# First stage: deviations seven tiles at a time, and edge features gathered and split in the mixing stage by VectorE

### What does this kernel compute?

```python
xn = _layernorm(x)                                  # (x - mean) / sqrt(var + 1e-5)
# edge attention (8 heads of 32)
h = xn @ W.T
enc = relu(edge_attr @ edge_W.T + edge_b)           # edge_attr: 3 numbers an edge
alpha = h[src].a_src + h[dst].a_dst + sum(enc * h[dst])
out = segment_sum(h[src] * segment_softmax(leaky_relu(alpha), dst), dst)
# mixing: linear attention of second order over all nodes, with q, k, v from xn
x = x + out + mix(xn)
x = x + experts(_layernorm(x))
```

### What does the change do?

In the first stage SP now loads two batches of x, then the weights, the third batch, the biases, and the last four batches. DVE measures 14 tiles before the loop and the others in it, one a tile, 14 tiles ahead. The deviations are computed in seven batches of seven tiles (`variance` on DVE, five instructions; `root` on ACT, with the epsilon as its bias; `settle` on DVE, two instructions), two of them before the loop. Five tiles are normalised before `tcol_i` is computed. The pieces of index work hung on tiles come four tiles later. The gather, the split and the store of the edge features leave the stage, from POOL, ACT and DVE.

In the mixing stage POOL issues one gather of features ahead of row groups 0, 6, ... 42; DVE does the three casts and two subtractions of batch b at the ends of units 3b + 2, 3b + 3 and 3b + 4; SP stores the parts of batch b behind row group 8 + 6b, after waiting for the third cast. `tcol_i` is kept for it. The ring of the gathered rows now lies in the memory of `x_all`, which the stage doesn't use.

```diff
@@ stage_start, SP
-                for b in range(NX):
+                def load_x(b):
                     sp.dma_start(x_all[:, b * XB:(b + 1) * XB, :], ins["x"][:, b * XB:(b + 1) * XB, :]).then_inc(x_in[b], 16)
+                load_x(0)
+                load_x(1)
                 sp.dma_start(w_nat[:], ins["w_nat"]).then_inc(fold_in, 16)
...
+                load_x(2)
                 sp.dma_start(b_all[:, 0:2 * C], ins["b_qkv"][0:2 * C].unsqueeze(0)).then_inc(bias_in, 16)
...
+                for b in range(3, NX):
+                    load_x(b)
@@ stage_start, POOL
-                def features(b):
-                    wait(pool, f_split[2], b - FR + 1)
-                    pool.indirect_dma_start(out=feats[0:SP, b % FR, :], out_offset=None, in_=ins["edge_f"], in_offset=at(b)).then_inc(f_in[b % FR], 16)
-                def keep_parts(b):
-                    pool.wait_ge(f_split[2], b + 1)
-                    steps_of = scr["step_parts"].rearrange("(p u) r (q e) -> u q p r e", u=2, q=4)[b // 4, b % 4]
-                    pool.dma_start(steps_of, f_parts[0:SP, b % 4]).then_inc(f_stored[b % 4], 16)
...
@@ stage_start, ACT
+                def root(b):
+                    act.wait_ge(var_made, b + 1)
+                    A.activation(t1[:, batch(b)], var[:, batch(b)], ACT.Sqrt, bias=eps[:, 0:1]).then_inc(std_made, 1)
-                    for part in range(3):
-                        for b in splits(i, part):
-                            split(b, part)
@@ stage_start, DVE
+                def variance(b):
+                    q = batch(b)
+                    dve.wait_ge(stats_made, (b + 1) * XB)
+                    V.tensor_tensor(t0[:, q], stats[:, q, 1], stats[:, q, 4], ALU.subtract)
+                    V.tensor_tensor(t2[:, q], stats[:, q, 2], stats[:, q, 5], ALU.add)
+                    link(V.tensor_tensor(total[:, q], stats[:, q, 1], stats[:, q, 4], ALU.add))
+                    link(V.scalar_tensor_tensor(out=t0[:, q], in0=t0[:, q], scalar=0.25, in1=t0[:, q], op0=ALU.mult, op1=ALU.mult))
+                    V.scalar_tensor_tensor(out=var[:, q], in0=t2[:, q], scalar=1.0 / C, in1=t0[:, q], op0=ALU.mult, op1=ALU.add).then_inc(var_made, 1)
+                def settle(b):
+                    q = batch(b)
+                    dve.wait_ge(std_made, b + 1)
+                    link(V.reciprocal(keep["rstd"][:, q], t1[:, q]))
+                    link(V.scalar_tensor_tensor(out=keep["nmr"][:, q], in0=total[:, q], scalar=-0.5, in1=keep["rstd"][:, q], op0=ALU.mult, op1=ALU.mult))
...
                 for i in range(NT + 4):
-                    if i + R - 1 < NT:
-                        normalise(i + R - 1)
+                    n_ = i + R - 1
+                    if n_ < NT:
+                        if n_ % XB == 0 and n_ // XB > 1:
+                            settle(n_ // XB)
+                        normalise(n_)
+                    if i + 2 * XB < NT:
+                        measure(i + 2 * XB)
+                        if i % XB == XB - 1:
+                            variance(i // XB + 2)
@@ stage_mix, SP
+                    if q >= 8 and q % 6 == 2 and (q - 8) // 6 < BATCHES:
+                        b = (q - 8) // 6
+                        sp.wait_ge(ef_cast, 3 * (b + 1))
+                        steps_of = scr["step_parts"].rearrange("(p u) r (q e) -> u q p r e", u=2, q=4)[b // 4, b % 4]
+                        sp.dma_start(steps_of, e_parts[0:SP, b % 2]).then_inc(ef_stored[b % 2], 16)
@@ stage_mix, POOL
+                def features(b):
+                    wait(pool, ef_cast, 3 * (b - 1))
+                    pool.indirect_dma_start(out=ef[0:SP, b % 2, :], out_offset=None, in_=ins["edge_f"],
+                                            in_offset=bass.IndirectOffsetOnAxis(ap=keep["tcol_i"][0:SP, b:b + 1], axis=0)).then_inc(ef_in[b % 2], 16)
                 for q in range(NP - NA):
+                    if q % 6 == 0 and q // 6 < BATCHES:
+                        features(q // 6)
@@ stage_mix, DVE
+                def split(b, part):
+                    if part == 0:
+                        dve.wait_ge(ef_in[b % 2], 16 * (b // 2 + 1))
+                        wait(dve, ef_stored[b % 2], 16 * (b // 2))
+                    else:
+                        dve.wait_ge(ef_left, 2 * b + part)
+                    x = ef[0:SP, b % 2].rearrange("p (f e) -> p f e", e=GE)
+                    y = e_parts[0:SP, b % 2, part * EF:(part + 1) * EF, :]
+                    V.tensor_copy(y, x).then_inc(ef_cast, 1)
+                    if part < 2:
+                        dve.wait_ge(ef_cast, 3 * b + part + 1)
+                        V.tensor_tensor(x, x, y, ALU.subtract).then_inc(ef_left, 1)
...
+                    if u > 1 and (u - 2) // 3 < BATCHES:
+                        split((u - 2) // 3, (u - 2) % 3)
```

More of the change, by code:

```diff
@@ L39 @@
 PRE_OF = 4
+BATCHES = 8
 NEG = -1.0e36
@@ L233, in stage_start @@
         tcol = s.sb("tcol", [P, SB])
-        tcol_i = s.sb("tcol_i", [P, SB], I32)
+        tcol_i = keep["tcol_i"]
         got = s.sb("got", [P, SB, GE + 1], I32)
@@ L322, in stage_start, with batch @@
         d_stored = s.sem2("d_stored", RP)
-        def split_at(b):
-            return 6 + 4 * b
-        def splits(i, part):
-            return [b for b in range(SB) if split_at(b) + 3 * part == i]
+        def batch(b):
+            return slice(b * XB, (b + 1) * XB)
         with nc.Block() as block:
@@ L408, in _ @@
                 pool.dma_start(scr["turns"][:, KS:2 * KS].unsqueeze(0), jrow_i.rearrange("p (w k) -> p w k", k=KS)).then_inc(turns_out, 16)
-                for b in range(2, FR):
-                    features(b)
                 for b in range(SB):
@@ L518, in second_part @@
                     A.copy(parts[:, i % RP, 1, 0:C], rest[:, i % RP, :]).then_inc(part1, 1)
-                def split(b, part):
-                    if part:
-                        act.wait_ge(f_left[part - 1], b + 1)
-                    else:
-                        act.wait_ge(f_in[b % FR], 16 * (b // FR + 1))
-                        wait(act, f_stored[b % 4], 16 * (b // 4))
-                    A.copy(f_parts[0:SP, b % 4, part * EF:(part + 1) * EF, :], feats[0:SP, b % FR].rearrange("p (f e) -> p f e", e=GE)).then_inc(f_split[part], 1)
+                root(0)
+                root(1)
                 put(0)
@@ L531, in _ @@
                     u = i % R
+                    if i >= XB and i % XB == 0 and i // XB + 1 < NX:
+                        root(i // XB + 1)
                     if i + 2 < NT:
@@ L580, in _ @@
                     V.tensor_scalar(less[:, b, :], thr[:], last_f[:, b:b + 1], None, ALU.is_gt).then_inc(less_made, 1)
-                measure(0)
+                for i in range(XB):
+                    measure(i)
                 dve.wait_ge(e_done, 1)
@@ L587, in _ @@
                 V.tensor_scalar(past, steps[0:NJ, :], f[:, 0:1], None, ALU.is_ge).then_inc(past_made, 1)
-                measure(1)
-                measure(2)
+                variance(0)
+                for i in range(XB, 2 * XB):
+                    measure(i)
+                variance(1)
+                settle(0)
+                for i in range(R - 1):
+                    normalise(i)
+                settle(1)
+                V.memset(keep["b_rows"][:], 0.0)
+                V.memset(keep["w_rows"][:], 0.0)
                 dve.wait_ge(j_done, 1)
@@ L734, in _ @@
                         bias_part(i - 3)
[L735 to L737 removed]
+                    elif 10 <= i < 10 + SB:
+                        relative(i - 10)
+                    elif i == 18:
                         breaks()
[L739 removed]
+                    elif i == 19:
                         step_flags()
[L741 removed]
+                    elif i == 24:
                         chains()
[L743 to L746 removed]
+                    if 20 <= i < 24:
+                        penalties(2 * (i - 20))
+                        penalties(2 * (i - 20) + 1)
+                    elif i == 25:
                         V.tensor_copy(rel_b[0:SP], rel[0:SP, :, 1:GE + 1]).then_inc(bf_made, 1)
[L748 to L754 removed]
+                    if 24 <= i < 24 + SB:
+                        sources(i - 24)
+                    if 28 <= i < 28 + 2 * SB and i % 2 == 0:
+                        places((i - 28) // 2)
         s.free()
@@ L1149, in stage_mix @@
         idx = s.sb("idx", [P, dims["S"] * TG], I32)
-        rows = s.sb("rows", [P, RF, TD, SRC_W])
+        rows = keep["x_all"][:].rearrange("p t c -> p (t c)")[:, 0:RF * TD * SRC_W].rearrange("p (u m w) -> p u m w", u=RF, m=TD)
+        ef = s.sb("ef", [P, 2, EF * GE])
+        e_parts = s.sb("e_parts", [P, 2, EP, GE], BF16)
         ps_s = s.ps("ps_s", [P, HH, 512])
@@ L2447, in build @@
                 den_blk=kit.sb("den_blk", [P, 2, P]), ls=kit.sb("ls", [P, 2]), v0=kit.sb("v0", [P, 2]))
-            keep.update(w_qkv=kit.sb("w_qkv", [P, 2, 3 * C]), c_out=kit.sb("c_out", [P, 2 * H]), in_range=kit.sb("in_range", [P, 1]))
```

(1 more changed line is left out.)

110 lines of the change are left out of this document (30 added, 80 removed).

### Where does the old version spend its time?

How to read it: one execution, slowest core, us unless ns; L and a number is a source line. 1 busy time by engine, 2 the same in 40 slices (tenths; PEclk the granted TensorE clock), 3 DMA queues, 4 the chain that set the end, 5 groups by cost and what they waited for, 6 DMA issues and landing times. The chain is left out here.

```text
span 3873.0 us, 73592 instructions
## 1 busy us (share of the span) xinstructions
PE 3352.3 (87%) x21975; PEld 1733.6 (45%) x21975; DVE 2699.8 (70%) x5251; ACT 2220.6 (57%) x6012; POOL 1774.6 (46%) x1859
## 2 busy tenths in 40 slices
PE   5499989977888888888888888887799999999999
PEld 4344423323333333333333333333466666666665
DVE  8399933339999999999999999999623333333333
ACT  4466555646777777777777777777333333333332
POOL 4177756647777777777777777774000000000000
PEclk8699999989999999999999999999679999999999
DMA  7667666667777777777777777775220000000000
GB/s 219 175 195 217 213 201 221 219 195 229 231 231 231 231 231 231 231 231 230 231 231 231 231 231 231 231 230 157 68 76 1 9 10 5 5 9 9 0 9 9
DMA packets 374964, 617.40 MB, mean 159 GB/s; under 512 B 83560, under 2 KB 244711, under 8 KB 374368
## 3 DMA queue, kind: packets, MB, share of 16 engines
q1 hardware_dynamic: 274098, 344.90, 28.7%
q0 software_dynamic: 93408, 257.23, 23.6%
q10 hardware_dynamic: 7104, 11.01, 0.8%
HBM read 514.64 MB, written 98.17 MB: 158 GB/s over the span
## 5 line engine op out<-in xcount | busy, mean ns | idle before, releaser
L1683 POOL DMA_INDIRECT s_rows<-scratch_src_rows,s_idx_w x1356 | 1293.2, 954 | 559.4 <-issue 273.7
L1741 PE MATMUL s_ps_a<-s_rows,s_hot_e 128*64 128x264 f32 x3616 | 508.1, 400 | 175.5 <-DVE ke_sums L1986 143.1
L2357 DVE SCALAR_TENSOR_TENSOR kx_y_all<-e_ps_o,kx_gate,kx_y_all 128x256 f32 (+1 forms) x392 | 173.6, 480 | 684.7 <-PE e_ps_o L2412 684.7
L1911 DVE SCALAR_TENSOR_TENSOR s_enc<-s_enc,s_a_dst,s_ps_d 128x512 f32<-128x512 f32 x904 | 631.2, 740 | 3.8 <-PE s_ps_d L1710 3.6
L1785 ACT ACTIVATE s_enc<-s_ps_f 128x1024 f32<-128x1024 f32 x452 | 460.5, 1019 | 256.5 <-PE s_ps_s L1723 214.8
L1993 DVE TENSOR_TENSOR s_rows<-s_rows,s_ps_x 128x1024 f32<-128x1024 f32 x452 | 545.8, 1208 | 2.1 <-ACT s_a_w L1840 2.1
L1854 ACT ACTIVATE s_hot_e<-k_iota_row,s_rel_w 128x64 f32<-128x64 f32 x1808 | 480.3, 338 | 0.4 <-PE s_ps_a L1741 0.4
L2371 ACT ACTIVATE ke_sums<-e_ps,kx_b,kx_g 128x448 f32<-128x448 f32 x224 | 162.2, 724 | 513.2 <-PE e_ps L2391 513.2
L1986 DVE TENSOR_TENSOR ke_sums<-s_ps_a,ke_sums 128x264 f32 x904 | 384.8, 426 | 79.8 <-DVE ke_sums L1986 63.6
L1741 PEld LDWEIGHTS s_ps_a<-s_rows,s_hot_e 128*64 128x64 f32 x3616 | 251.7, 137 | 392.1 <-issue 280.8
L2391 PE MATMUL e_ps<-kx_xT,ke_sums 128*128 (+1 forms) x896 | 348.4, 542 | 6.2 <-PEq L179 6.2
(11 more groups left out here) (280 smaller groups left out, 4544.5 us busy)
## 6 DMA issues: line engine op xcount, KB each, us to landing
s_table<-scratch_dst_parts SPq DMA_DIRECT2D x904, 96.0 KB
s_rows<-scratch_pre_rows SPq DMA_DIRECT2D x113, 528.0 KB, 3.8
s_relb<-scratch_rel_rows SPq DMA_DIRECT2D x226, 256.0 KB
scratch_pre_rows<-m_rows SPq DMA_DIRECT2D x57, 528.0 KB
scratch_pre_rows<-n_rows SPq DMA_DIRECT2D x56, 528.0 KB
s_rows<-scratch_src_rows,s_idx_w POOLq DMA_INDIRECT x1356
s_feat<-scratch_step_parts SPq DMA_DIRECT2D x226, 54.0 KB
s_pen_w<-scratch_pen_rows SPq DMA_DIRECT2D x228, 48.1 KB
```

The costliest lines, as they stand in the source:

```text
L1683: pool.indirect_dma_start(out=rows[:, d % R, m, :], out_offset=None, in_=scr["src_table"], in_offset=bass.IndirectOffsetOnAxis(ap=idx_w[:, ...
L1741: last = PE.matmul(ps_a[t * WN:(t + 1) * WN, sub, 0:SRC_W], hot_e[:, d % 3, 2 * sub + t, :], rows[:, d % R, 2 * sub + t, :], start=True, s ...
L1911: V.scalar_tensor_tensor(out=enc[:, d % 3, c, :], in0=enc[:, d % 3, c, :], scalar=a_dst[:, c:c + 1], in1=ps_d[:, c, :], op0=ALU.add, op1=A ...
```

### How long did it take before?

| | us |
|---|---|
| median of 3 runs (3879.48 to 3880.74) | 3879.89 |
| the profiled execution, its own time | 3874.79 |
| its span | 3873.0 |
| first stage | 0 to 188 |
| key-value stage | 188 to about 488 |
| mixing stage | about 488 to 849 |
| edges, combining, experts | 849 to the end |

### What was predicted before the run?

The first-stage loop was taken as bound by DVE's instructions plus waits for stores: 24 + 95.2 + 20 + 12.3 = 151.5 instead of 188, 36.5 us less, mixing stage 0. Forecast 3843 us, range 3833 to 3864.

### Did it help?

The edit saved 1.0% of the run time.

The kernel after took 3841.3 us (median of 4 runs, 3838.1 to 3845.5) against 3879.7 for the kernel before on the same chip; the ratio is 0.9896, with a 95% interval of 0.9884 to 0.9909. Forecast were 3843 and 3833 to 3864. The profiled execution of the kernel after is the longest of its four, 3845.5 (span 3843.7), against 3874.8 before; so these two traces are 29.3 us apart, not 38.4.

What follows compares the result with a forecast made beforehand.

Steps and rivals of the forecast that it cites:

- the forecast case: Whole kernel: 19 to 47 us gained from the first stage, chance 0.74; central time 3843.
- The loop's start: First stage: loop begins at 24, between 22.5 and 26, which is 9.4 us earlier.
- DVE's work: First-stage loop: normalisations and remainders leave, measures and deviation batches enter; 93.6 becomes 95.2 us, merely exchanged.
- The stalls: First-stage loop: DVE's wait for ACT's first cast falls from 49.8 to 20 us, bounds 10 and 38.
- The tail: End of first stage: 12.3 us from DVE's last work to the next stage's first transfer, kept as before.
- The mixing stage: Added casts, subtractions, gathers and stores are covered by free engine time: 0 us lost, at most 5.
- The model of the loop: First-stage loop: DVE's busy 93.6 plus waits 49.8 fill 143.4 of 144.3 us, so work and stalls add.
- My floor for SP, 124.6: First stage: earliest end by SP's pace, from first store at 26.1, 49 tiles at 1.93, plus 3.9.
- The 25.5 us for the bytes that leave: First stage: 7.0 MB of feature gathers and parts leave q0, worth 25.5 us by its rate.
- Rival (2): First stage: SP's issue, landing and ring bind, not bytes; stalls stay 38 to 50, gain 12.5 at 44; chance 0.15.
- Rivals (3) and (4): Mixing stage: (3) gives back 12 to 30 us, chance 0.06; (4) casts awaiting gathers stall TensorE, time 3896, chance 0.05.
- the 12 estimated in the prediction: Mixing stage: by a Trainium skill rule, 24 casts of 0.5 would hold POOL 12 us, which it could spare.

Runs made afterwards that it cites:

- start_only: Kernel before with only the new start (load order, deviations by seven tiles); edge features stay in the first stage, four tiles later: 3876.3 us, ratio 1.0002.
- move_only: Kernel before with only the edge features' gathers, casts, subtractions and stores moved to the mixing stage, old start kept: 3851.4 us, ratio 0.9937.
- no_split_in_start: Kernel before with only the first cast of each batch; 16 ACT casts and 16 DVE subtractions removed from the first stage: 3885.5 us, ratio 1.0012.
- stores_only_mix: Kernel after without feature gathers, casts and subtractions in the mixing stage; SP stores zeros there: 3845.6 us, ratio 0.9909.
- together_halves: Kernel after with a tile's parts stored in one transfer instead of two, each table block read by two transfers: 4045.3 us, ratio 1.0425.
- ring14: Kernel after with 14 instead of 8 buffers for the parts in the first stage: 3844.6 us, ratio 0.9901.
- together_before: Kernel before with a tile's parts stored in one transfer and each table block read by two; POOL's stores stay: 4089.6 us, ratio 1.0536.

### Why was the prediction right?

The number was right, in the forecast case: 3841.3 us for 3843. What was foreseen is that POOL's stores in the first stage made SP's late, and that the same work costs nothing in the mixing stage. The model behind the sum was wrong, and that the sum came out is in part luck: by the same sum start_only and move_only were off by 11 us each, and the two errors cancel in the whole change. Point by point:

- **The loop's start, 24 forecast: 22.5.** I took the middle of 22.5 to 26 for the biases' load, but they were not the last: the fold was. Its matmuls end at 20.9, and DVE mixes the biases at 21.6, right behind its copies. Between the forecast and the row lies 1.5 us of gain, and by SP's first store 2.0.
- **DVE's work, 95.2 forecast: 92.6** from 22 to 152.2. The sum of the exchanged pieces held.
- **The stalls, 20 forecast: 24.0**, between the bounds 10 and 38.
- **The tail, 12.3 forecast: 11.7** (140.5, DVE's last, to 152.2). The stage ended at 152.2, forecast 151.5.
- **The mixing stage, 0 forecast: 0.** It is 361.4 long, TensorE busy 339.8, and its matmuls wait for VectorE four times, at most 0.8 us (forecast: none over 1 us). SP waited up to 12.6 us per batch, forecast 7 rising to 15. The cover that I named, the gap before the next unit's first instruction, was enough; stores_only_mix confirms it.
- **The model of the loop: wrong.** "The loop is DVE's instructions one behind another plus waits for stores" is true as bookkeeping, of after too (92.6 + 24.0 fill 22.5 to 140.5 but for 1.4). I read it as a cause, and counted 1 us of DVE's work as 1 us of time. In no_split_in_start 11.3 us less of it gained nothing, and in start_only some 17 us more cost 3.0. The exchange of work on DVE did no harm in my sum only because what came in was as much as what went. That was luck.
- **"With nothing of POOL in the way, SP issues a tile's stores every 1.93 us": the row was there, and I used it for the tail alone.** My floor for SP, 124.6, counts 49 tiles at 1.93 and leaves out the 16 smaller transfers (12.5 us of issue) and the drawn-out issues (12.0); SP's last store of parts ends at 148.8. Before, with 39.2 us drawn out, SP's issuing was 92% of the loop, after it is 87%.
- **The 25.5 us for the bytes that leave: right in size, wrong in what.** The removed stores draw out SP's issues by 30.0 us (39.2 to 9.2) and the stage shrinks by 26.0; the gathers of features, 2.8 of the 7.0 MB in that term, are worth less than 1 us, which is within the spread. A bit under half of the cost of the stores is the form of their pieces, which a rate by bytes does not know.
- **Rival (2)** named SP's chain and gave it 12.5 us of gain, since it took POOL's stores to be no part of it. The chain was the bound, but what POOL stores lengthens it. From 22 to 127 us together_halves moves 223 GB/s at a share of 0.69 and the kernel after 183 at 0.67; before it was 185, all far from the 411 of the x loads, so the number of bytes was not the limit. The rule of the Trainium skill that I had weighed ("DMA: Bandwidth & Descriptors", section "Where 436 GB/s comes from") agrees with that: the size of the loop's traffic bound nothing. It did not follow that taking the stores away gains little.
- **Rivals (3) and (4)** did not come. The mis-sized term there: I gave the issue of a features store 5 us from the count of its pieces, 1026, and it takes 0.28.

### What carries over to other kernels?

Add up what the issuing queue does in a loop before you call an engine or a wait its bound: the busy times don't count issues, and here SP, at 92%, hid behind "ACT waits for a store". If that queue is full, neither less work on the engines nor deeper rings help (no_split_in_start, ring14); fewer and simpler transfers on it do (together_before), and so does keeping another queue's scattered stores out of the loop. A layout in DRAM is read more often than it is written: 49 cheaper stores gained 23 us, and 904 dearer loads cost over 200.

### What was not expected of the hardware?

- Another queue's store stretches the issue of a transfer, not only its landing: 4.19 us instead of 1.28 for two stores of parts.
- The length of an issue is not a price per piece. 128 pieces of 768 bytes take 0.607 at the median; a transfer of 0.5 KB between them takes 0.61 as well (`k_w_rows` at 64.26, above); the same store of rows takes 0.59 behind such a pair and 0.32 behind one transfer of 1536-byte pieces; and the store of 1026 pieces of 512 bytes in the mixing stage takes 0.284:

```profile
L1184 SPq DMA_DIRECT2D scratch_step_parts<-m_e_parts x8: 284/284/292, 520.6 to 778.2; - x8
```

- POOL's row gathers beside the split have a mean of 964 ns and a maximum of 1385; without the split (stores_only_mix) the mean is 947. What is added is felt by 17 ns per gather, 4 us of POOL in all and not the 12 estimated in the prediction for casts that hold POOL, and the stage does not notice. With the casts on ACT (act_split) the mean is still 959, so they are the smaller part of it; the subtractions and the feature gathers were not told apart.
